# Products of scores and of weighted values added up by accumulating transposes instead of accumulating identity matmuls

## The chip, the cores and the metric

The kernel runs on one NeuronCore of a Trainium2 chip. The metric is the device time of one execution in microseconds (us). The engines are TensorE (PE in the profile, with PEld for its weight loads), VectorE (DVE), ScalarE (ACT), GpSimd (POOL) and SyncE (SP), which issues DMAs. PSUM is the memory that TensorE writes; here it is one tensor `ps` of 8 banks, each 128 partitions x 512 f32.

## The reference, cut to what matters

The layer has three parts on x of 128 tokens x 256: a cross attention over 2048 context tokens, a small attention in which every token attends over its own heads, and a mixture of 8 experts. The change touches the second part alone:

```
q = split(x @ Wq.T) * SCALE; k = split(x @ Wk.T)       # per token 32 sub-heads of 8 numbers
v = (x @ Wv.T)                                          # per token 16 heads of 16 numbers
att = einsum('bnqd,bnkd->bnqk', q, k)                   # per token a 32 x 32 table, a sum over d = 0..7
att = softmax(att)
diff = att[..., :16, :16] - lam * att[..., 16:, 16:]    # per token 16 x 16
out = einsum('bnah,bhnd->bnad', diff, v)                # per token a sum over 16 heads h
out = out * rsqrt(mean(out*out, over the 16 d) + EPS) * (1 - LAM_INIT)
x = x + out @ Wo.T + bo
```

## The kernel before, in words

The order of work is written out by hand: each engine has its own list of instructions, and semaphores tie them together. There is no loop over tiles in the part that matters here; the 128 tokens are the 128 partitions, and everything is done once.

**First part.** Cross attention, up to about 88 us, then its output projection and x1 (lines 768 to 827 on TensorE). Two matmuls of identity with `wo_s` (`open_sum`, L814) write a start value into banks 6 and 7, one while VectorE divides by the softmax sums (`normalise(1)`, L1042) and one while VectorE forms x1.

**Projections.** `project_split` (L640, six matmuls for each result) gives q (bank 4), k (bank 5), the last 96 columns of k once more for GpSimd (bank 2) and v (bank 1). ScalarE copies q to `qd` (L390), the part of k to `kd` (L393) and v to `vd` (L396). It then rounds weights of the experts (`gate_up_hi(5)`, L374, `down_hi(0)` and `down_hi(1)`, L380).

**Scores.** For each of 8 values of d and each half of the 32 query sub-heads there is a product of 128 x 512, outer product of q and k per token. VectorE makes 11 of the 16 (L1105) and GpSimd 5 (L539). Two of them go straight to PSUM. Two pairs on VectorE (`pair_of_products`, L1119) and two on GpSimd (L549) are added before they are handed on. TensorE adds what is left into bank 6 (half 0) and bank 7 (half 1) by matmuls with the identity as weights, `add_score` (L840): 10 of them, and each stands as two instructions of 512 columns in the trace, as every plain f32 matmul here does. Then `keep_clock(18)` (L646), 36 idle matmul instructions of 128 columns.

**Softmax.** VectorE takes the maximum (L1138, L1139), subtracts it (L1140), ScalarE takes the exponential (L403), VectorE sums and inverts (L1150, L1151) and forms `dif` with GpSimd (L553, L1155, L1159). GpSimd does `gate_up_lo(5)` (L515) between its products and its part of `dif`.

**Weighted values.** Eight products of 128 x 512, each for two heads: five on VectorE (L1165), three on GpSimd (L560). One pair and some halves are added on VectorE (L1178, L1182, L1183) and GpSimd (L567). TensorE adds blocks of 256 columns into bank 0, `add_heads` (L860): 11 matmuls, 22 instructions. The last raises `pv_done`.

**Norm of the heads.** After `pv_done` ScalarE squares (L409), VectorE sums over the 16 of each head (L1186), ScalarE takes the root (L412), VectorE inverts and scales (L1188, L1189), TensorE turns the result (L625), and projection, x2 and the experts follow. SP waits on `pv_done` before it loads the weights of experts 6 and 7.

A transpose (`nc.tensor.transpose`, `turn`) has the data as weights and the identity as moving operand; it stands as one instruction of 128 columns.

Of the kernel before, what the change touches and what calls it, by code (L numbers as in the profile page):

```python
# [24 lines left out]
ALU = mybir.AluOpType  # L25
ACT = mybir.ActivationFunctionType
AX = mybir.AxisListType
# [41 lines left out]
C_ALL = C_TRI + E * E  # L69


def constants():
# [13 lines left out]
    c[q, C_SEL + 32 * (q // 64) + q % 32] = 1.0  # L86
    c[:, C_TRI:C_TRI + E * E] = np.tril(np.ones((E, E)), -1).reshape(-1)
# [3 lines left out]
def perceiver_layer(nc, x, ctxT, mask2, cst, norm_w, wk, wv, wqg, wo, wqkv, wo2, bo, lams, wr, wgu, wdn, out):  # L91
    with ExitStack() as ctx:
# [32 lines left out]
        prod = [at(f"prod{i}", [P, 1024], 64 + 4 * i) for i in range(D2)]  # L125
        shifted = at("shifted", [P, SUB, SUB], 128)
# [37 lines left out]
        sq, ssq, rms = sb("sq", [P, NH, HD]), sb("ssq", [P, NH]), sb("rms", [P, NH])  # L164
# [33 lines left out]
        k_again, sums_open = sem("keys_for_pool_projected"), sem("score_sums_opened")  # L198
# [11 lines left out]
        sq_done = sem("square_done")  # L210
# [97 lines left out]
        def _(act):  # L308
# [88 lines left out]
            gate_up_hi(POOL_HI + 1)  # L397
            down_hi(0)
            down_hi(1)
            for half in range(2):  # L400
                act.wait_ge(shifted_ready, half + 1)
                rows = slice(half * NH, (half + 1) * NH)
                nc.scalar.activation(shifted[:, rows, :], shifted[:, rows, :], ACT.Exp).then_inc(sexp, 1)  # L403
# [5 lines left out]
            nc.scalar.activation(sq[:], ps[:, 0, 0:C].rearrange("p (h d) -> p h d", h=NH), ACT.Square,  # L409
                                 scale=rstd[:, 1:2]).then_inc(sq_done, 1)  # L410
            act.wait_ge(var_ready, 3)
            nc.scalar.activation(rms[:], ssq[:], ACT.Sqrt, bias=cs[:, C_EPS:C_EPS + 1],  # L412
                                 scale=1.0 / (HD * (1.0 - LAM_INIT) ** 2)).then_inc(root_kept, 1)
# [37 lines left out]
        def _(pool):  # L451
# [92 lines left out]
            product(1, 5).then_inc(pool_part, 1)  # L544
            for half in range(2):
                cols = slice(half * BANK, (half + 1) * BANK)
                link(product(half, 6))
                link(product(half, 7))
                nc.gpsimd.tensor_tensor(prod[6][:, cols], prod[6][:, cols], prod[7][:, cols], ALU.add).then_inc(pool_part, 1)  # L549
# [16 lines left out]
            link(weighted(14, prod[3][:, 0:BANK]))  # L566
            nc.gpsimd.tensor_tensor(prod[3][:, 0:C], prod[3][:, 0:C], prod[3][:, C:2 * C], ALU.add).then_inc(pool_pv, 1)  # L567
            down_lo(0)
            down_lo(1)
            pool.wait_ge(var_ready, 4)  # L570
# [11 lines left out]
        def _(pe):  # L582
# [229 lines left out]

            def open_sum(half):
                return nc.tensor.matmul(ps[:, 6 + half, :], ident, wo_s[:].rearrange("p k c -> p (k c)"), start=True,  # L814
                                        stop=False, skip_group_check=True)

            pe.wait_ge(w_split, 1)
            open_sum(0)
            turn_heads(1)
            keep_clock(3, 4)  # L820
            pe.wait_ge(oT_kept, 2)
            project_split(ps[:, 2, 0:C], oT_hi, oT_lo, wo_hi, wo_lo, slice(0, C), (oT_rest, 2)).then_inc(wo_done, 1)
            open_sum(1).then_inc(sums_open, 1)
            keep_clock(2)
# [13 lines left out]
            def add_score(half, sem, count, buf, last=False):  # L838
                pe.wait_ge(sem, count)
                return nc.tensor.matmul(ps[:, 6 + half, :], ident, prod[buf][:, half * BANK:(half + 1) * BANK],  # L840
                                        start=False, stop=last, skip_group_check=True)

            add_score(0, dve_part, 2, 1)
            add_score(0, dve_part, 3, 2)
            add_score(0, dve_part, 4, 5)
            pe.wait_ge(dve_part, 5)
            add_score(1, pool_part, 1, 5)
            add_score(1, dve_part, 6, 1)
            add_score(0, pool_part, 2, 6)
            add_score(0, dve_part, 7, 4, last=True).then_inc(s_done, 1)  # L850
            add_score(1, dve_part, 8, 3)
            add_score(1, dve_part, 9, 4)
            add_score(1, pool_part, 3, 6, last=True).then_inc(s_done, 1)
            keep_clock(18)

            def add_heads(sem, count, src, first=False, last=False):
                pe.wait_ge(sem, count)
                blocks = range(src.shape[-1] // C)
                for h in blocks:
                    ins = nc.tensor.matmul(ps[:, 0, 0:C], ident, src[:, h * C:(h + 1) * C],  # L860
                                           start=first and h == 0, stop=last and h == blocks[-1])
                return ins

            add_heads(pv_part, 1, prod[0][:, 0:BANK], first=True)
            add_heads(pv_part, 2, prod[0][:, BANK:2 * BANK])
            add_heads(pool_pv, 1, prod[2][:, 0:BANK])
            add_heads(pv_part, 3, prod[1][:, 0:BANK])
            add_heads(pool_pv, 2, prod[2][:, BANK:2 * BANK])
            add_heads(pv_part, 4, prod[1][:, BANK:BANK + C], last=True).then_inc(pv_done, 1)
            keep_clock(8, 3)  # L870
# [71 lines left out]
        def _(dve):  # L942
# [170 lines left out]
            def pair_of_products(half, d, bank):  # L1113
                own = part(half, d + 1)
                product(half, d, ps[:, bank, :]).then_inc(vchain, 1)
                product(half, d + 1, own).then_inc(vchain, 1)
                chain[0] += 2
# [166 lines left out]
```

## Time and profile before

| | |
|---|---|
| median of 3 runs | 164.11 us (163.57 to 164.98) |
| the profiled execution | 164.94 us |
| its span in the trace | 163.1 us |
| TensorE, VectorE, GpSimd, ScalarE busy | 95%, 67%, 70%, 54% of the span |

The span runs from the first to the last recorded instruction; the 1.8 us between it and the time of the execution lie around it. TensorE's 95% holds idle matmuls (`keep_clock`) and says little of the part that is changed: there the chain of waits has to be read.

### The profile page before, as it was taken

The numbers are of one execution on the slowest core, as the hardware profiler recorded it, in microseconds if no ns is written. First come the engines' busy times: TensorE is split into PE (matmuls) and PEld (weight loads), VectorE is DVE, ScalarE is ACT, GpSimd is POOL, SyncE is SP. The second block draws the span as 40 slices with busy tenths as digits, with TensorE's granted clock in tenths as the row PEclk, the third lists the DMA queues.
The fourth block names the chain that finished last, engine by engine and source line by source line (L and its number), as shares of the span: only waits on it lengthen the run. The fifth ranks groups of instructions, "written<-read, shape, count | busy, mean of one in ns | idle before, by whom it ended". The sixth has DMA issues, their size and how long they took to land.

```text
span 163.1 us, 3351 instructions
## 1 busy us (share of the span) xinstructions
PE 155.3 (95%) x1332; PEld 129.5 (79%) x1332; DVE 109.9 (67%) x189; ACT 88.4 (54%) x158; POOL 114.6 (70%) x77
## 2 busy tenths in 40 slices
PE   7995999999999999999999999997999999999993
PEld 7863799997878888888887784496898888888893
DVE  0695898778997868986614669799445645434452
ACT  3475534447758777768795347150151499433440
POOL 1033999959998019999996599988930079999900
PEclk9999999999999999999999999999999999999999
DMA  4994049999999599503407500000291684000000
GB/s 156 316 321 174 0 100 209 270 243 233 217 215 205 121 362 416 237 0 78 183 4 287 227 2 6 0 0 0 44 416 58 256 334 184 4 0 0 0 0 32
DMA packets 6595, 24.10 MB, mean 148 GB/s; under 512 B 1330, under 2 KB 2098, under 8 KB 4788
## 3 DMA queue, kind: packets, MB, share of 16 engines
q1 hardware_dynamic: 6292, 23.37, 46.5%
q10 hardware_dynamic: 288, 0.52, 1.0%
q8 instruction: 10, 0.16, 0.4%
q14 instruction: 5, 0.04, 0.1%
HBM read 17.47 MB, written 0.13 MB: 108 GB/s over the span
## 4 chain that ended last, share of the span: by engine, by line
PE 77%; DVE 11%; DMA 5%; SPq 3%; issue 2%; ACT 1%; DVEq 0%
PE ps L640 16%; PE ps L587 10%; PE ps L692 9%; PE ps L706 8%; PE ps L665 8%; PE ps L923 7%; PE ps L840 6%; DMA nw<-in_norm_w 5%; DVE part_max L1030 4%; PE ps L860 3%; PE ps L646 2%; PE ps L907 2%; SPq L238 2%; SPq L242 1%; PE ps L630 1%
## 5 line engine op out<-in xcount | busy, mean ns | idle before, releaser
L1030 DVE TENSOR_REDUCE part_max<-ps 128x1 f32<-128x1024 f32 x32 | 37.9, 1219 | 8.5 <-PE ps L665 8.4
L364 ACT ACTIVATE probs<-ps 128x512 f32<-128x512 f32 x64 | 35.2, 598 | 11.5 <-PE ps L692 11.1
L515 POOL TENSOR_TENSOR gate_up_lo<-gate_up,gate_up_hi 128x1024 fp32r<-128x1024 f32 x16 | 37.9, 2385 | 1.8 <-ACT gate_up_hi L374 1.4
L520 POOL TENSOR_TENSOR down_lo<-down,down_hi 128x1024 fp32r<-128x1024 f32 x8 | 18.9, 2397 | 9.0 <-ACT down_hi L380 9.0
L706 PE MATMUL ps<-probs,vals 128*32 128x128 f32 x512 | 17.3, 276 | 0.0
L1222 DVE SCALAR_TENSOR_TENSOR th<-th,ps 128x512 f32<-128x512 f32 x8 | 5.5, 688 | 15.0 <-ACT th L430 14.9
L706 PEld LDWEIGHTS ps<-probs,vals 128*32 128x32 f32 x512 | 13.0, 109 | 2.2
L526 POOL CAST gate_up_hi<-gate_up 128x1024 fp32r<-128x1024 f32 x8 | 8.1, 1040 | 8.0 <-DMA gate_up<-in_wgu 8.0
L430 ACT ACTIVATE th<-ps,half_rstd 128x512 f32<-128x512 f32 x8 | 5.5, 685 | 12.5 <-PE ps L640 12.5
L692 PE MATMUL ps<-qstack,kstack_a 98*128 98x256 f32 x64 | 11.6, 299 | 0.2 <-ACT vals L352 0.2
L646 PEld LDWEIGHTS ps<-cs 128*128 128x128 f32 x90 | 11.0, 192 | 1.0 <-issue 1.0
L692 PEld LDWEIGHTS ps<-qstack,kstack_a 98*128 98x128 f32 x64 | 9.6, 188 | 2.7 <-ACT probs L364 0.8
L646 PE MATMUL ps<-cs 128*128 128x128 f32 x90 | 11.3, 275 | 0.0
L692 PE MATMUL ps<-qstack,kstack_b 98*128 98x256 f32 x64 | 10.9, 299 | 0.0
L692 PEld LDWEIGHTS ps<-qstack,kstack_b 98*128 98x128 f32 x64 | 9.1, 188 | 2.0 <-ACT probs L364 0.8
L352 ACT ACTIVATE vals<-ps 128x256 f32<-128x256 f32 x16 | 6.1, 384 | 7.8 <-PE ps L587 7.8
L640 PE MATMUL ps<-gate_up_hi,x1T_hi 128*128 128x512 f32 x32 | 10.2, 399 | 0.0
L665 PE MATMUL ps<-kstack_a,qstack 98*128 98x512 f32 x32 | 9.7, 404 | 0.3 <-DVE part_max L1030 0.3
L640 PE MATMUL ps<-gate_up_hi,x1T_lo 128*128 128x512 f32 x32 | 10.0, 394 | 0.0
L640 PE MATMUL ps<-gate_up_lo,x1T_hi 128*128 128x512 f32 x32 | 9.9, 391 | 0.0
L471 POOL TENSOR_SCALAR kstack_b<-mask_u,cs 2x2048 fp32r<-2x2048 uint8 x4 | 8.2, 2056 | 2.1 <-PE ps L587 1.8
L840 PE MATMUL ps<-prod,cs 128*128 128x512 f32 x20 | 9.1, 602 | 0.1
(198 smaller groups left out, 349.2 us busy)
## 6 DMA issues: line engine op xcount, KB each, us to landing
gate_up<-in_wgu SPq DMA_DIRECT2D x8, 1024.0 KB, 5.9
down<-in_wdn SPq DMA_DIRECT2D x8, 512.0 KB, 4.5
kstack_a<-k_hi SPq DMA_DIRECT2D x8, 256.0 KB, 5.1
kstack_b<-k_hi SPq DMA_DIRECT2D x8, 256.0 KB, 5.8
ctx_raw<-in_ctxT SPq DMA_DIRECT2D x3, 512.0 KB, 6.5
kstack_a<-k_lo SPq DMA_DIRECT2D x4, 256.0 KB, 6.1
kstack_b<-k_lo SPq DMA_DIRECT2D x4, 256.0 KB, 6.2
wqkv_s<-in_wqkv SPq DMA_DIRECT2D x1, 768.0 KB, 7.7
```

Source lines behind the costliest of these rows:

```text
L364: nc.scalar.activation(probs[g % PT][:], ps[:, score_bank(g), :], ACT.Exp).then_inc(expd, 1)
L515: nc.gpsimd.tensor_tensor(gu_lo[e][:, kc, :], gu_w[e][:, kc, :], gu_hi[e][:, kc, :].bitcast(F32), ALU.subtract).then_inc(gu_lo_done, 1)
L520: nc.gpsimd.tensor_tensor(dn_lo[e][:], dn_w[e][:], dn_hi[e][:].bitcast(F32), ALU.subtract).then_inc(dn_lo_done, 1)
L587: last = nc.tensor.matmul(dst, a(kc), b(kc), start=(kc == 0 and n == 0), stop=(kc == KC - 1 and n == 2))
L640: last = nc.tensor.matmul(dst, a[:, kc, :], w[:, kc, cols], start=(n == 0 and kc == 0), stop=(n == 2 and kc == KC - 1))
L646: nc.tensor.matmul(ps[:, bank, 0:P], a, a, start=True, stop=True)
L665: last = nc.tensor.matmul(ps[:, 2 * (a % 2) + n, :], qstack[0:KROWS, p, j, :], stack(p)[0:KROWS, keys], start=True, stop=True)
L692: last = nc.tensor.matmul(ps[:, score_bank(g), n * 2 * T:(n + 1) * 2 * T], stack(p)[0:KROWS, kb * P:(kb + 1) * P], qstack[0:KROWS, p, :, : ...
L706: last = nc.tensor.matmul(ps[row:row + VW, *acc_place(p)], vals[:, kb, 2 * p + j, :], probs[g % PT][:, (2 * n + j) * T:(2 * n + j + 1) * T ...
L840: return nc.tensor.matmul(ps[:, 6 + half, :], ident, prod[buf][:, half * BANK:(half + 1) * BANK], start=False, stop=last, skip_group_check ...
L923: last = nc.tensor.matmul(ps[:, 0, 0:C], a[:, e % 2, ic * T:(ic + 1) * T], b[e][:, ic, :], start=(e == 0 and n == 0 and ic == 0), stop=(e ...
L1030: nc.vector.tensor_reduce(part_max[:, a:a + 1], ps[:, 2 * (a % 2):2 * (a % 2) + 2, :], AX.XY, ALU.max).then_inc(piece_max, 1)
```

## The change

- All 16 products of the scores go to SBUF and are handed to TensorE one by one; the sums of pairs on VectorE and GpSimd, the two products written to PSUM and the two `open_sum` matmuls are gone (`keep_clock(3, 4)` and `keep_clock(6)` stand where they were).
- `add_score` now adds a product by four accumulating transposes of 128 x 128: the product is the weights, the identity moves, and bank 6 or 7 collects the scores turned. ScalarE copies each half out in two pieces (`keep_turned_scores`), and TensorE turns it back by four transposes into bank 0 (half 0) or bank 2 (half 1), where VectorE's softmax reads it. The order of TensorE is all of half 0, four adds of half 1, half 0 back, the rest of half 1, half 1 back.
- In ScalarE's list the copy of half 0 stands ahead of `down_hi(0)` and `down_hi(1)`, that of half 1 behind them and ahead of both exponentials.
- The eight products of weighted values are handed on unadded, and `add_heads` adds each by four accumulating transposes into banks 6 and 7, where the result stands turned.
- The norm is made from the turned result: ScalarE squares each 128 x 128 half, TensorE multiplies the squares by a constant 128 x 8 matrix that sums over a head and holds the factors, ScalarE takes the root of that with `qscale` as scale. Beside it VectorE copies the halves and TensorE turns them back into bank 0.
- `keep_clock(18)` becomes `keep_clock(3, 4)` and `keep_clock(16, 4)`; `keep_clock(8, 3)` becomes `keep_clock(3, 3)` and `keep_clock(6, 3)`.

```diff
+C_HEAD = C_TRI + E * E
+C_ALL = C_HEAD + 8
...
+    c[q, C_HEAD + q // HD] = D2 ** 0.5 / (HD * (1.0 - LAM_INIT) ** 2)
...
+        sT = at("sT", [P, 2, 4, T], 148)
...
+            def keep_turned_scores(half):
+                act.wait_ge(sT_done, half + 1)
+                for n in range(2):
+                    nc.scalar.activation(sT[:, half, 2 * n:2 * n + 2, :],
+                                         ps[:, 6 + half, 2 * n * T:(2 * n + 2) * T].rearrange("p (c t) -> p c t", c=2),
+                                         ACT.Copy).then_inc(sT_kept, 1)
+
+            keep_turned_scores(0)
             down_hi(0)
             down_hi(1)
+            keep_turned_scores(1)
...
             act.wait_ge(pv_done, 1)
-            nc.scalar.activation(sq[:], ps[:, 0, 0:C].rearrange("p (h d) -> p h d", h=NH), ACT.Square,
-                                 scale=rstd[:, 1:2]).then_inc(sq_done, 1)
-            act.wait_ge(var_ready, 3)
-            nc.scalar.activation(rms[:], ssq[:], ACT.Sqrt, bias=cs[:, C_EPS:C_EPS + 1],
-                                 scale=1.0 / (HD * (1.0 - LAM_INIT) ** 2)).then_inc(root_kept, 1)
+            nc.scalar.activation(sq[:, 1, :], ps[:, 7, 0:T], ACT.Square).then_inc(sq_done, 1)
+            act.wait_ge(uT_kept, 1)
+            nc.scalar.activation(sq[:, 0, :], ps[:, 6, 0:T], ACT.Square).then_inc(sq_done, 1)
+            act.wait_ge(ssq_done, 1)
+            nc.scalar.activation(rms[:], ps[:, 4, 0:NH], ACT.Sqrt, bias=cs[:, C_EPS:C_EPS + 1],
+                                 scale=qscale[:, 0:1]).then_inc(root_kept, 1)
...
             pool.wait_ge(q2_kept, 2)
-            product(1, 5).then_inc(pool_part, 1)
-            for half in range(2):
-                cols = slice(half * BANK, (half + 1) * BANK)
-                link(product(half, 6))
-                link(product(half, 7))
-                nc.gpsimd.tensor_tensor(prod[6][:, cols], prod[6][:, cols], prod[7][:, cols], ALU.add).then_inc(pool_part, 1)
+            for half, d in ((0, 6), (0, 7), (1, 5), (1, 6), (1, 7)):
+                product(half, d).then_inc(pool_part, 1)
             gate_up_lo(5)
...
-            link(weighted(14, prod[3][:, 0:BANK]))
-            nc.gpsimd.tensor_tensor(prod[3][:, 0:C], prod[3][:, 0:C], prod[3][:, C:2 * C], ALU.add).then_inc(pool_pv, 1)
+            weighted(14, prod[3][:, 0:BANK]).then_inc(pool_pv, 1)
...
-            def open_sum(half):
-                return nc.tensor.matmul(ps[:, 6 + half, :], ident, wo_s[:].rearrange("p k c -> p (k c)"), start=True,
-                                        stop=False, skip_group_check=True)
-
-            pe.wait_ge(w_split, 1)
-            open_sum(0)
+            keep_clock(3, 4)
             turn_heads(1)
             keep_clock(3, 4)
+            pe.wait_ge(w_split, 1)
             pe.wait_ge(oT_kept, 2)
             project_split(ps[:, 2, 0:C], oT_hi, oT_lo, wo_hi, wo_lo, slice(0, C), (oT_rest, 2)).then_inc(wo_done, 1)
-            open_sum(1).then_inc(sums_open, 1)
-            keep_clock(2)
+            keep_clock(6)
...
-            def add_score(half, sem, count, buf, last=False):
+            def add_score(half, sem, count, d, first=False, last=False):
                 pe.wait_ge(sem, count)
-                return nc.tensor.matmul(ps[:, 6 + half, :], ident, prod[buf][:, half * BANK:(half + 1) * BANK],
-                                        start=False, stop=last, skip_group_check=True)
-
+                for c in range(4):
+                    ins = nc.tensor.matmul(ps[:, 6 + half, c * T:(c + 1) * T],
+                                           prod[d][:, half * BANK + c * P:half * BANK + (c + 1) * P], ident,
+                                           is_transpose=True, start=first and c == 0, stop=last and c == 3,
+                                           skip_group_check=True)
+                return ins
+
+            def turn_scores_back(half):
+                for n in range(2):
+                    pe.wait_ge(sT_kept, 2 * half + n + 1)
+                    for c in (2 * n, 2 * n + 1):
+                        last = nc.tensor.transpose(ps[:, 2 * half, c * P:(c + 1) * P], sT[:, half, c, :], ident)
+                last.then_inc(s_done, 1)
+
+            add_score(0, dve_part, 1, 0, first=True)
             add_score(0, dve_part, 2, 1)
             add_score(0, dve_part, 3, 2)
-            add_score(0, dve_part, 4, 5)
-            pe.wait_ge(dve_part, 5)
-            add_score(1, pool_part, 1, 5)
-            add_score(1, dve_part, 6, 1)
-            add_score(0, pool_part, 2, 6)
-            add_score(0, dve_part, 7, 4, last=True).then_inc(s_done, 1)
-            add_score(1, dve_part, 8, 3)
-            add_score(1, dve_part, 9, 4)
-            add_score(1, pool_part, 3, 6, last=True).then_inc(s_done, 1)
-            keep_clock(18)
+            add_score(0, pool_part, 1, 6)
+            add_score(0, dve_part, 4, 3)
+            add_score(0, dve_part, 5, 4)
+            add_score(0, pool_part, 2, 7)
+            add_score(0, dve_part, 6, 5, last=True).then_inc(sT_done, 1)
+            add_score(1, dve_part, 7, 0, first=True)
+            add_score(1, pool_part, 3, 5)
+            add_score(1, dve_part, 8, 1)
+            add_score(1, dve_part, 9, 2)
+            turn_scores_back(0)
+            add_score(1, pool_part, 4, 6)
+            add_score(1, dve_part, 10, 3)
+            add_score(1, dve_part, 11, 4)
+            add_score(1, pool_part, 5, 7, last=True).then_inc(sT_done, 1)
+            keep_clock(3, 4)
+            turn_scores_back(1)
+            keep_clock(16, 4)
 
             def add_heads(sem, count, src, first=False, last=False):
                 pe.wait_ge(sem, count)
-                blocks = range(src.shape[-1] // C)
-                for h in blocks:
-                    ins = nc.tensor.matmul(ps[:, 0, 0:C], ident, src[:, h * C:(h + 1) * C],
-                                           start=first and h == 0, stop=last and h == blocks[-1])
+                for h in range(2):
+                    for c in range(KC):
+                        ins = nc.tensor.matmul(ps[:, 6 + c, 0:T], src[:, h * C + c * P:h * C + (c + 1) * P], ident,
+                                               is_transpose=True, start=first and h == 0, stop=last and h == 1)
                 return ins
 
             add_heads(pv_part, 1, prod[0][:, 0:BANK], first=True)
+            add_heads(pool_pv, 1, prod[2][:, 0:BANK])
             add_heads(pv_part, 2, prod[0][:, BANK:2 * BANK])
-            add_heads(pool_pv, 1, prod[2][:, 0:BANK])
             add_heads(pv_part, 3, prod[1][:, 0:BANK])
             add_heads(pool_pv, 2, prod[2][:, BANK:2 * BANK])
-            add_heads(pv_part, 4, prod[1][:, BANK:BANK + C], last=True).then_inc(pv_done, 1)
-            keep_clock(8, 3)
+            add_heads(pv_part, 4, prod[1][:, BANK:2 * BANK])
+            add_heads(pv_part, 5, prod[4][:, 0:BANK])
+            add_heads(pool_pv, 3, prod[3][:, 0:BANK], last=True).then_inc(pv_done, 1)
+            keep_clock(3, 3)
+            for c in range(KC):
+                pe.wait_ge(uT_kept, c + 1)
+                last = nc.tensor.transpose(ps[:, 0, c * P:(c + 1) * P], uT[:, c, :], ident)
+            last.then_inc(u_turned, 1)
+            for c in (1, 0):
+                pe.wait_ge(sq_done, 2 - c)
+                last = nc.tensor.matmul(ps[:, 4, c * 8:(c + 1) * 8], sq[:, c, :], cs[:, C_HEAD:C_ALL], start=True, stop=True)
+            last.then_inc(ssq_done, 1)
+            keep_clock(6, 3)
             pe.wait_ge(o_ready, 3)
...
-            def pair_of_products(half, d, bank):
-                own = part(half, d + 1)
-                product(half, d, ps[:, bank, :]).then_inc(vchain, 1)
-                product(half, d + 1, own).then_inc(vchain, 1)
-                chain[0] += 2
-                dve.wait_ge(vchain, chain[0])
-                nc.vector.tensor_tensor(own, ps[:, bank, :], own, ALU.add).then_inc(dve_part, 1)
-
             def scores_products():
-                dve.wait_ge(sums_open, 1)
-                product(0, 0, ps[:, 6, :]).then_inc(dve_part, 1)
-                for d in (1, 2, 5):
-                    product(0, d, part(0, d)).then_inc(dve_part, 1)
-                product(1, 0, ps[:, 7, :]).then_inc(dve_part, 1)
-                product(1, 1, part(1, 1)).then_inc(dve_part, 1)
-                pair_of_products(0, 3, 3)
-                dve.wait_ge(q2_kept, 2)
-                pair_of_products(1, 2, 2)
-                product(1, 4, part(1, 4)).then_inc(dve_part, 1)
+                for half, n in ((0, 6), (1, 5)):
+                    for d in range(n):
+                        product(half, d, part(half, d)).then_inc(dve_part, 1)
 
             def softmax_shift(half):
                 rows = slice(half * NH, (half + 1) * NH)
-                sc = ps[:, 6 + half, :].rearrange("p (a k) -> p a k", k=SUB)
+                sc = ps[:, 2 * half, :].rearrange("p (a k) -> p a k", k=SUB)
...
-            own = prod[1][:, 0:BANK]
-            weighted(4, ps[:, 2, :]).then_inc(vchain, 1)
-            weighted(6, own).then_inc(vchain, 1)
-            chain[0] += 2
-            dve.wait_ge(vchain, chain[0])
-            nc.vector.tensor_tensor(own, ps[:, 2, :], own, ALU.add).then_inc(pv_part, 1)
-            own = prod[1][:, BANK:BANK + C]
-            link(weighted(8, ps[:, 3, :]))
-            dve.wait_ge(pool_pv, 3)
-            link(nc.vector.tensor_tensor(own, ps[:, 3, 0:C], prod[3][:, 0:C], ALU.add))
-            nc.vector.tensor_tensor(own, ps[:, 3, C:2 * C], own, ALU.add).then_inc(pv_part, 1)
-
+            weighted(4, prod[1][:, 0:BANK]).then_inc(pv_part, 1)
+            weighted(6, prod[1][:, BANK:2 * BANK]).then_inc(pv_part, 1)
+            weighted(8, prod[4][:, 0:BANK]).then_inc(pv_part, 1)
+
+            dve.wait_ge(pv_done, 1)
+            nc.vector.tensor_copy(uT[:, 0, :], ps[:, 6, 0:T]).then_inc(uT_kept, 1)
             dve.wait_ge(sq_done, 1)
-            nc.vector.tensor_reduce(ssq[:], sq[:], AX.X, ALU.add).then_inc(var_ready, 1)
+            nc.vector.tensor_copy(uT[:, 1, :], ps[:, 7, 0:T]).then_inc(uT_kept, 1)
+            dve.wait_ge(u_turned, 1)
             dve.wait_ge(root_kept, 1)
```

## Rows read from the trace of the kernel before

**Rows 1.** The page: span, and TensorE's granted clock in 40 slices.

```profile
span 163.1 us, 3351 instructions
...
PEclk9999999999999999999999999999999999999999
```

**Rows 2.** Chain of waits in order of time: start us, us, what.

```profile
96.79 9.09 PE ps L840 x20
...
105.90 0.71 DVE ps L1138
...
111.15 5.08 PE ps L860 x22
...
116.25 0.48 ACT sq L409
...
117.21 0.32 ACT rms L412
...
117.84 0.49 DVE o L1189
...
118.38 0.44 PE ps L625 x2
```

**Rows 3.** Timelines of TensorE, short stretches: start us, us, engine, line, operation.

```profile
96.46 0.28 PE L640 MATMUL ps<-wqkv_hi,x1T_lo 128*128 128x256 f32 x1
...
97.75 3.17 PE L840 MATMUL ps<-prod,cs 128*128 128x512 f32 x7
...
105.70 4.18 PE L646 MATMUL ps<-cs 128*128 128x128 f32 x36
...
19.81 1.04 PE L756 MATMUL ps<-cs,q_tok 128*96 128x128 f32 x8
...
136.57 0.60 PE L907 MATMUL ps<-cs,th 128*128 128x128 f32 x4
...
123.63 0.59 PE L888 MATMUL ps<-wr_s,x1T_lo 128*128 128x8 f32 x4
...
0.99 3.57 PE L646 MATMUL ps<-warm 128*128 128x128 f32 x15 [0.99 <-POOL power L460]
...
91.02 1.02 PE L814 MATMUL ps<-wo_s,cs 128*128 128x512 f32 x2
```

**Rows 4.** Timelines of VectorE: products of the scores, weighted values, last addition.

```profile
95.45 0.70 DVE L1105 TENSOR_TENSOR ps<-qd,ps 128x512 f32<-128x512 f32 x1 [1.18 <-PE ps L640]
...
96.06 1.88 DVE L1105 TENSOR_TENSOR prod<-qd,ps 128x512 f32<-128x512 f32 x3
...
110.41 1.28 DVE L1165 TENSOR_TENSOR prod<-dif,ps 128x512 f32<-128x512 f32 x2
...
115.04 0.42 DVE L1183 TENSOR_TENSOR prod<-ps,prod 128x256 f32<-128x256 f32 x1
```

**Rows 5.** Timelines of GpSimd between 96 and 114 us.

```profile
96.42 3.18 POOL L539 TENSOR_TENSOR prod<-qd,kd 128x512 f32<-128x512 f32 x3
...
104.38 4.67 POOL L515 TENSOR_TENSOR gate_up_lo<-gate_up,gate_up_hi 128x1024 fp32r<-128x1024 f32 x2
...
109.00 0.63 POOL L553 TENSOR_TENSOR dif<-shifted,srec 128x256 f32<-128x256 f32 x1
...
110.45 3.22 POOL L560 TENSOR_TENSOR prod<-dif,vd 128x512 f32<-128x512 f32 x3 [0.82 <-DVE dif L1159]
```

**Rows 6.** Timelines of ScalarE, and copies of 128 x 128 out of PSUM.

```profile
96.78 0.38 ACT L396 ACTIVATE vd<-ps 128x256 f32<-128x256 f32 x1 [0.53 <-PE ps L640]
...
97.06 1.99 ACT L374 ACTIVATE gate_up_hi<-gate_up 128x1024 fp32r<-128x1024 f32 x2
...
98.95 1.99 ACT L380 ACTIVATE down_hi<-down 128x1024 fp32r<-128x1024 f32 x2
...
87.77 0.28 ACT L358 ACTIVATE oT_hi<-ps 128x128 fp32r<-128x128 f32 x1 [1.19 <-PE ps L776]
...
87.54 0.29 DVE L1074 COPY acc_s<-ps 128x128 f32<-128x128 f32 x1 [0.75 <-PE ps L706]
```

More of the change, by code:

```diff
@@ L68 @@
 C_TRI = C_SEL + 64
-C_ALL = C_TRI + E * E
+C_HEAD = C_TRI + E * E
+C_ALL = C_HEAD + 8
 def constants():
@@ L163, in perceiver_layer @@
         lsum, lexp, nlam = sb("lsum", [P, 2]), sb("lexp", [P, 2]), sb("nlam", [P, 1])
-        sq, ssq, rms = sb("sq", [P, NH, HD]), sb("ssq", [P, NH]), sb("rms", [P, NH])
+        sq, uT, rms = sb("sq", [P, KC, T]), sb("uT", [P, KC, T]), sb("rms", [P, NH])
         x2 = sb("x2", [P, C])
@@ L197, in perceiver_layer @@
         oT_ready, oT_kept, wo_done = sem("oT_ready"), sem("oT_kept"), sem("wo_done")
-        k_again, sums_open = sem("keys_for_pool_projected"), sem("score_sums_opened")
+        k_again = sem("keys_for_pool_projected")
+        sT_done, sT_kept = sem("turned_scores_done"), sem("turned_scores_kept")
         qkv_done, q2_kept, v2_kept = sem("qkv_done"), sem("q2_kept"), sem("v2_kept")
@@ L209, in perceiver_layer @@
         root_kept = sem("root_kept")
-        sq_done = sem("square_done")
+        sq_done, uT_kept, ssq_done, u_turned = sem("square_done"), sem("uT_kept"), sem("sum_of_squares"), sem("u_turned")
         logit_done, lg_ready, lex_done = sem("logits_done"), sem("logits_ready"), sem("logits_exp")
@@ L565, in _ @@
             weighted(12, prod[2][:, BANK:2 * BANK]).then_inc(pool_pv, 1)
-            link(weighted(14, prod[3][:, 0:BANK]))
-            nc.gpsimd.tensor_tensor(prod[3][:, 0:C], prod[3][:, 0:C], prod[3][:, C:2 * C], ALU.add).then_inc(pool_pv, 1)
+            weighted(14, prod[3][:, 0:BANK]).then_inc(pool_pv, 1)
             down_lo(0)
             down_lo(1)
-            pool.wait_ge(var_ready, 4)
+            pool.wait_ge(var_ready, 3)
             root(2, msq[:, 1:2], 1.0, LN_EPS)
@@ L1209, in _ @@
             link(nc.vector.tensor_tensor(rk2[:], other, mine, ALU.is_equal))
-            link(nc.vector.tensor_tensor(rk2[:], rk2[:], cs[:, C_TRI:C_ALL].rearrange("p (i j) -> p i j", i=E), ALU.mult))
+            link(nc.vector.tensor_tensor(rk2[:], rk2[:], cs[:, C_TRI:C_HEAD].rearrange("p (i j) -> p i j", i=E), ALU.mult))
             link(nc.vector.tensor_tensor(rk[:], rk[:], rk2[:], ALU.add))
```

## The prediction

> **What bounds the kernel now.** I read the page first: TensorE is granted its full clock in all 40 slices [rows 1]. Then the chain of waits. From 96.79 to 118.38 us it runs through the changed code in five steps [rows 2]: 9.09 us of TensorE adding score products; softmax on VectorE from 105.90; TensorE adding weighted values from 111.15; the norm of the heads from 116.25 (square, sum, root, inverse and scale); the turn of the result at 118.38. Nothing else decides there, so time taken out of these steps is gained, if no other engine is then late.
>
> Then the timelines. TensorE pays two instructions for each add, 20 in 9.09 us, and seven in a row take 3.17 us: about 0.44 each, 0.88 an add [rows 2, 3]. VectorE makes a product every 0.60 us (three in 1.88, the last lasting 0.69) [rows 4], GpSimd one every 1.06 (three in 3.18) [rows 5]. So 16 products could be there at 102.2; what is on the chain is mainly TensorE.
>
> **Prices.** Eight transposes in a row take 1.04 us and four take 0.60 [rows 3]: 0.11 each, the last lasting 0.27. As 68 of them multiply the rounding, I take 0.109. Four move a 128 x 512 product: 0.44 against 0.88. No transpose in this trace adds to what is in PSUM. The bound below is 0.11, that above is 0.22, twice that, what a plain f32 matmul of 128 columns costs in its two instructions (36 of them in 4.18 us [rows 3]). I take 0.11: it is the same instruction, and the plain matmuls that add in L840 pay by columns as those do that don't add (0.44 for 512, 0.12 for 128).
>
> **Before the scores.** The two start values go (1.02 us each [rows 3]); 6 and 12 idle instructions take their place, of 0.12 each, the extra ones 0.7 and about 1.0 us. Both lie beside VectorE's work on the softmax sums and on x1. Price 0 while they do; uncovered, some tenths.
>
> **Scores.** The first add waited for the second product, 96.79; now it needs the first, ready at 96.15 [rows 4], so it follows the last projection, 96.46 + 0.11 = 96.57 [rows 3]. VectorE's 11 products end at 95.45 + 10 x 0.60 + 0.69 = 102.14, GpSimd's five at 96.42 + 5 x 1.06 = 101.7; in the order of the adds none is late. TensorE then runs without a gap: 64 transposes and the four that turn half 0 back, 68 x 0.109 = 7.41, to 103.98; the last result is there 0.2 later (0.27 + 0.04 for the handoff - 0.11), 104.18. Turning half 0 back needs ScalarE's two copies. Half 0 is summed at 100.2; ScalarE has been free since 98.95 + 0.1 [rows 6], its copies of 128 x 256 take 0.38 and the second starts 0.28 after the first [rows 6], so they are there at 100.9, and TensorE wants them at 101.8: hidden. Behind them the two `down_hi` (1.99 [rows 6]) end at 102.8, 1.4 us before half 1 is summed: hidden too; without that slack they would cost up to 1.04, one of them.
>
> The way back of half 1 lies open: two copies, 0.28 + 0.38 = 0.66, then two transposes on an idle engine, 0.44 by the pair at 118.38 [rows 2], and two handoffs of 0.04: 104.18 + 0.66 + 0.52 = 105.36. VectorE began at 105.90. **Scores: -0.54.** `keep_clock(3, 4)` (0.7) ends at 104.65, ahead of the copies. Half 0's maximum starts earlier, at 102.4, but its exponential is queued behind ScalarE's copies, until 104.9; it is wanted only once VectorE is through with half 1's maximum and subtraction, some 1.6 us after 105.36.
>
> **Softmax.** 105.90 to 110.41 holds VectorE and one exponential and is unchanged. GpSimd is rid of two additions and of its queue: `gate_up_lo(5)` started at 104.38 and its part of `dif` waited until 109.00 [rows 5]; now 101.7 + 4.67 = 106.4, in time. `keep_clock(16, 4)`, 32 x 0.12 = 3.8, ends 0.4 us earlier against the softmax than 36 did. Price 0.
>
> **Weighted values.** From VectorE's first product to the square it takes 110.41 to 116.25 = 5.84 [rows 2, 4]; the last addition ends at 115.46 [rows 4]. Now: first product and handoff 0.74, first add from idle 0.49 (0.16 + 3 x 0.109), seven more at 0.436 = 3.05, last result 0.20: 4.48. The producers end at 4 x 0.60 + 0.69 = 3.1 (VectorE) and 0.04 + 3.22 = 3.26 (GpSimd [rows 5]), ahead of TensorE, which wants the last at 3.8. **-1.36.**
>
> **Norm of the heads.** From `pv_done` to the root it took 117.21 - 116.25 = 0.96 [rows 2]. Now: a copy on VectorE beside the first square (0.29, 0.28 [rows 6]), handoff, the other copy beside the other square, 0.29 more: 0.66. Then the second half is turned back, 0.14 until the next instruction, and four matmul instructions of 8 columns (four take 0.59 [rows 3]), and a handoff: 1.47. From the root to the turn 1.17 stays. **+0.51.** The idle matmuls there: 6 end 0.5 after `pv_done`, when the first copy has been ready for 0.2, and 12 end just at the turn. Bounds: 0.3 if the matmuls overlap the turning, 0.9 if each handoff costs 0.1 more.
>
> **After that.** Everything to the end hangs on this chain: SP's loads at `pv_done` start 1.9 us earlier, and GpSimd's `down_lo` too. I move it by the sum.
>
> **Sum.** -0.54 - 1.36 + 0.51 = -1.4. The profiled execution: 164.94 - 1.4 = 163.5 (span 163.1 - 1.4 = 161.7 [rows 1]). It lies 0.8 above the median of the three runs, so against that: 164.11 - 1.4 = **162.7**.
>
> **Rivals.**
> - *The clock falls* (slower). In the kernel now every long stretch of TensorE is plain matmuls; its longest run of transposes I found is eight [rows 3]. The change makes 7.4 us of nothing else, and 3.5 more. If that doesn't hold the upper of the two levels (2.4 against 1.2 GHz), from some point each takes twice as long. The price of the lower pace: 15 idle instructions at the start take 3.57 us, 0.23 each, against 0.12 later [rows 3], though the page shows the full clock for both. A fall halfway through the scores gives 34 x 0.109 = +3.7 and, if the idle matmuls bring it back under the softmax, 162.7 + 3.7 = 166.4; if it lasts through the 32 transposes of the weighted values, also +3.5 there and 1.6 on the idle matmuls, 171.5. It decides from 13 slow transposes on (13 x 0.109 = 1.4). Against it: eight in a row kept their 0.11, and they stream 128 columns as an idle matmul instruction does. Chance 0.13. The Trainium skill has this as a rule ("TensorE: Matmul & The Clock Gate", Part 4): the full clock "doesn't engage for transpose-mode". It measures about 275 ns for a transpose there; the trace has 0.27 us for one at the end of a row too, but with the full clock granted, so that the duration speaks for neither level. By the rule the time would be 166.4 or more, by the rows 162.7.
> - *Weight loads behind waits* (no change). So far TensorE's weights were the identity and could be loaded ahead of a wait; now they are the product itself. If each of the 24 adds loses 0.05 to 0.1, that is 1.2 to 2.4, and the time is 163.9 to 165.1. For it: the first transpose after an idle stretch costs some 0.17 in place of 0.11 (the pair at 118.38, 0.44 - 0.27 [rows 2, 3]). Against it: the data are there before TensorE comes to them, by the sum above, and in the row at 136.57 four transposes behind a wait that was over took no longer. Chance 0.20.
> - *More gain.* The norm costs nothing extra, or its copies overlap better: 161.9 to 162.2. Chance 0.04.
> - My case: 0.63, with a range of its own from 162.0 to 163.3 (the prices 0.107 to 0.115, the norm 0.3 to 0.9, and half a microsecond between runs).
>
> **How the numbers follow.** A measurement here tells about 1% from no change, 1.64 us; 162.7 is 1.4 below. Of my case 0.31 lies beyond 1%, 0.32 within. The clock gives slower 0.12, same 0.01; the weight loads faster 0.01, same 0.17, slower 0.02; more gain, faster 0.04. Faster 0.36, same 0.50, slower 0.14. The range 161.7 to 164.8 takes in the first case and most of the second and leaves out the clock (0.12) and some 0.06 at the ends.
>
> **What would show it.** Right: TensorE's group of score transposes lasts about 7.4 us with a start every 0.11; `pv_done` work begins 1.9 us earlier; from the first square to the turn of the result 2.6 us; the first slices after that unchanged but for the shift. Wrong: transposes at 0.22; a gap before each add's weight load; a fall in the granted clock between 97 and 114 us; ScalarE still in `down_hi` when half 1 is summed; TensorE in idle matmuls when the products of the weighted values or the turned copies are ready.

## The result, and the profile after

The changed kernel took 162.83 us (median of 14 runs, 162.28 to 163.38), the kernel before 163.57 us beside it (14 runs): ratio 0.9937, 95% interval 0.9913 to 0.9961, about 1.0 us less (the two medians themselves lie 0.74 apart). Forecast were 1.4 us less, 162.7 us. When the same two kernels were run again later it was 163.04 against 164.16, ratio 0.9928 (0.9897 to 0.9959). That 162.83 comes so close to 162.7 is in part luck: the forecast took 1.4 from a median of 164.11, and the kernel before took 163.57 this time.

The page of the changed kernel, span and granted clock, for [rows 1]:

```profile
span 160.9 us, 3513 instructions
...
PEclk9999999999999999999999999999999999999999
```

The span is 2.2 us shorter than that of the trace before, which is more than the ratio gives. The first product of the scores starts at 94.37 here and started at 95.45 there. Ahead of it the change touches only start values and idle matmuls of TensorE, and these are not the reason: in the twelve traces taken since it lay between 94.0 and 96.2, for the kernel before alone at 95.45 and 96.21, and in heads_only and before_shifted, which have the start values too, at 93.99 and 94.01. The two profiled executions of the kernel before, 164.94 and 165.70 us, differ by what lies ahead of this product and by nothing else. So I compare stretches, not spans: from one event of the chain to the next they repeat within 0.03 us in every trace of a kernel.

The chain of waits of the changed kernel in order of time (start us, us, what), for [rows 2]:

```profile
95.63 5.26 PE ps L845 x48
100.89 0.44 PE ps L855 x4
101.33 1.75 PE ps L845 x16
103.07 0.67 PE ps L656 x6
103.74 0.53 PE ps L855 x4
...
104.30 0.71 DVE ps L1157
...
108.65 0.70 DVE prod L1184
...
109.40 3.74 PE ps L883 x32
...
113.81 0.35 PE ps L898 x2
114.16 0.35 PE ps L902 x4
114.50 1.44 PE ps L656 x12
115.94 0.33 PE ps L635 x2
```

The five steps of before are there again. TensorE's two sums take 7.45 and 3.74 us in place of 9.09 and 5.08, and between the last score transpose (103.07) and the softmax (104.30) stands the new way through ScalarE and back. The chain names idle matmuls (L656) in places where ScalarE or VectorE is really waited for; a chain that follows TensorE's queue can't tell these apart.

By stretches, in us. "Predicted" is what the sum said of each.

| stretch | before, 2 traces | predicted | after, 2 traces |
|---|---|---|---|
| first product to the maximum of half 1 | 10.45 | 9.91 | 9.93 |
| to the first weighted value | 4.51, 4.54 | 4.51 | 4.36 |
| to the first square | 5.85 | 4.48 | 4.52 |
| to the turn of the result | 2.13 | 2.64 | 2.67 |
| first gate-up matmul to the last addition | 38.34, 38.33 | 38.34 | 38.62 |
| sum of the five | 61.28 | 59.88 | 60.10 |

-1.18 us, and 1 - 1.18/164 = 0.9928. What the table leaves out doesn't move: from the turn of the result to the first gate-up matmul of the experts it takes 3.85 and 3.84 us before and 3.84 after, and from the first turn ahead of the output projection (L776, now L786) to the first product 8.04 and 8.03 before and 8.08 and 8.09 after, so that the idle matmuls in place of the start values were rightly priced at about nothing.

### The profile page after: what moved, and what is told of

The parts are those of the page before. It is cut to its first block, busy times and chain, and to the rows that moved or that the text cites. A ratio compares the mean times of both kernels' runs of the same rounds, so it can differ in the third digit from the quotient of the medians.

```text
span 160.9 us, 3513 instructions
## 1 busy us (share of the span) xinstructions
PE 154.2 (96%) x1414; PEld 135.6 (84%) x1414; DVE 106.3 (66%) x185; ACT 89.8 (56%) x163; POOL 111.6 (69%) x74
## 4 chain that ended last, share of the span: by engine, by line
PE 72%; DMA 10%; SPq 9%; DVE 5%; issue 1%; ACT 0%; DVEq 0%
PE ps L650 17%; PE ps L702 11%; PE ps L716 10%; PE ps L957 7%; PE ps L675 7%; DMA kstack_a<-k_lo 6%; PE ps L845 4%; DMA nw<-in_norm_w 4%; SPq L265 4%; PE ps L656 4%; SPq L242 4%; PE ps L883 2%; PE ps L941 2%; PE ps L597 2%; PE ps L640 1%; SPq L246 1%
## 5 line engine op out<-in xcount | busy, mean ns | idle before, releaser
L656 PE MATMUL ps<-cs 128*128 128x128 f32 x108 | 14.0, 276 | 0.0
L656 PEld LDWEIGHTS ps<-cs 128*128 128x128 f32 x108 | 13.0, 192 | 0.0
L675 PE MATMUL ps<-kstack_b,qstack 98*128 98x512 f32 x32 | 8.7, 394 | 0.0
```

What stands on the lines that cost most here:

```text
L656: nc.tensor.matmul(ps[:, bank, 0:P], a, a, start=True, stop=True)
L675: last = nc.tensor.matmul(ps[:, 2 * (a % 2) + n, :], qstack[0:KROWS, p, j, :], stack(p)[0:KROWS, keys], start=True, stop=True)
```

## The experiments

All times are against the kernel before on the same chip. Stretches are read from each run's trace. The edits shown are cut to their main lines, and are against the changed kernel where nothing else is said.

**The change again**, for a second trace.

> The changed kernel once more, for its time on the same chip as the next three and for a second trace. Theory (the chain through the changed part is 1.46 us shorter in the trace: scores -0.52, softmax -0.16, weighted values -1.32, norm +0.54, and nothing outside it moves): ratio to the kernel before 0.991 (-1.46 us), from the first product to the turn of the result 21.5 us. Rival (part of it is given back in the experts, where the first pair of traces shows 45.06 us after the turn against 44.72): ratio 0.993 (-1.1 us), and from the turn to the end 45.1 us again.

Ratio 0.9928, first product to the turn 21.48 us (21.5 by the theory of its expectation), turn to the last addition 42.46 as in the first trace after, against 42.18 and 42.17 in those before. The rival's point holds: 0.28 us comes back in the experts, every time.

**One half of the change at a time.** Each kernel takes one part of the new code and leaves the other as it was.

scores_only takes back what the change did behind the softmax:

```diff
-            add_heads(pool_pv, 3, prod[3][:, 0:BANK], last=True).then_inc(pv_done, 1)
-            keep_clock(3, 3)
...
+            add_heads(pv_part, 4, prod[1][:, BANK:BANK + C], last=True).then_inc(pv_done, 1)
+            keep_clock(8, 3)
```

> The scores are added as in the changed kernel, the weighted values and the norm as in the kernel before. Theory: -0.5 us in the scores and -0.16 in the softmax, so ratio 0.996; GpSimd's and VectorE's sums come back in the weighted values, 5.84 us from the first product to the square, and the norm takes 2.13. Rival (the whole gain comes from the shorter way of the scores to the softmax, the rest is noise): ratio 0.993, the same as the whole change.

heads_only has that part new and the scores old, with the start values back:

```diff
+            add_score(1, pool_part, 3, 6, last=True).then_inc(s_done, 1)
+            keep_clock(18)
...
-            add_score(1, pool_part, 5, 7, last=True).then_inc(sT_done, 1)
-            keep_clock(3, 4)
-            turn_scores_back(1)
-            keep_clock(16, 4)
```

> The weighted values and the norm as in the changed kernel, the scores as in the kernel before, the two start values of the sums back too. Theory: -1.32 in the weighted values and +0.54 in the norm, -0.8 us in all, ratio 0.995. Rival (the norm's extra handoffs eat the gain of the weighted values when the scores are unchanged): ratio 0.999 to 1.000.

scores_only: ratio 0.9983 (0.9950 to 1.0016), stretches 9.93, 4.36, 5.86, 2.14. heads_only: 0.9992 (0.9958 to 1.0025), stretches 10.45, 4.54, 4.52, 2.67. Each stretch has its new value where its part is new and its old value elsewhere, so nothing is exchanged between the two parts. The ratios alone would have told neither from no change. Both have 38.60 and 38.61 in the experts.

**Where the softmax's 0.15 us comes from.** It goes with the scores. The two parts of `dif` in the timeline of heads_only, then in that of the changed kernel:

```profile
107.58 0.62 POOL L556 TENSOR_TENSOR dif<-shifted,srec 128x256 f32<-128x256 f32 x1
107.82 0.66 DVE L1168 SCALAR_TENSOR_TENSOR dif<-shifted,nlam,srec 128x256 f32<-128x256 f32 x1
```

```profile
106.89 0.62 POOL L564 TENSOR_TENSOR dif<-shifted,srec 128x256 f32<-128x256 f32 x1 [1.82 <-DVE srec L1170]
...
107.68 0.48 DVE L1174 SCALAR_TENSOR_TENSOR dif<-shifted,nlam,srec 128x256 f32<-128x256 f32 x1
```

In heads_only GpSimd comes late from `gate_up_lo(5)`, its part runs beside VectorE's, and VectorE's takes 0.66 us. In the changed kernel GpSimd is through at 107.51, before VectorE starts at 107.68, and the same instruction takes 0.48. The prediction had seen GpSimd come earlier [rows 5] and gave it no price, as nobody waits for it. That the two engines are in each other's way in SBUF fits, and the other traces with the old scores bear it out: where the two parts overlap by 0.35 us (before), 0.36 (before_shifted), 0.38 (heads_only) and 0.39 (before_again), VectorE's takes 0.63, 0.65, 0.66 and 0.67, and each time it ends 0.28 or 0.29 us after GpSimd's, as if it had waited for it. But no run varied this alone.

**Do transposes hold the clock?** One run makes every idle matmul in the stretch a transpose; another takes 32 idle matmuls out of the changed kernel.

```diff
+            def keep_turning(n, bank):
+                for _ in range(2 * n):
+                    nc.tensor.transpose(ps[:, bank, 0:P], ident, ident)
...
-            keep_clock(3, 4)
+            keep_turning(3, 4)
             turn_scores_back(1)
-            keep_clock(16, 4)
+            keep_turning(16, 4)
...
-            keep_clock(3, 3)
+            keep_turning(3, 3)
...
-            keep_clock(6, 3)
+            keep_turning(6, 3)
```

> The changed kernel with every idle matmul between the first score add and the turn of the result (56 instructions) made a transpose of the identity into the same bank. So TensorE executes transposes and nothing else, but for four matmul instructions of 8 columns, for 20 us. Theory (transposes hold the upper clock as plain matmuls do): every transpose 0.109 us, granted clock full, ratio to the kernel before 0.991 as the changed kernel. Rival (the rule that transposes don't count as busy for the clock, and the idle matmuls of the changed kernel save it): transposes of 0.21 us from some point, granted clock at one half in part of the stretch, 2 to 6 us longer, ratio 1.00 to 1.03.

Ratio 0.9938 (0.9893 to 0.9982), all stretches as in the changed kernel. TensorE's timeline:

```profile
95.65 5.42 PE L845 MATMUL ps<-cs,prod 128*128 128x128 f32 x48
100.90 0.60 PE L855 MATMUL ps<-cs,sT 128*128 128x128 f32 x4
101.34 1.91 PE L845 MATMUL ps<-cs,prod 128*128 128x128 f32 x16
103.09 0.82 PE L860 MATMUL ps<-cs 128*128 128x128 f32 x6
103.74 0.70 PE L855 MATMUL ps<-cs,sT 128*128 128x128 f32 x4
104.28 3.66 PE L860 MATMUL ps<-cs 128*128 128x128 f32 x32
```

Here L860 is the transposes of the identity. From 95.65 on there are 110 transposes, and the 68 of the scores take 7.44 us, 0.109 each. The granted clock stays at 1.00 through all of them, as the stretches of this run show (window: length, then busy time and instructions of PE, PEld, DVE, ACT and POOL, granted clock, DMA share, GB/s):

```profile
99.00:104.00 5.00, 5.00 (x47) 4.87 (x46) 3.77 (x7) 3.26 (x7) 5.00 (x4) 1.00 0.00 2
104.00:109.00 5.00, 3.93 (x36) 3.69 (x34) 4.28 (x10) 2.58 (x4) 1.99 (x3) 1.00 0.00 0
```

```diff
             turn_scores_back(1)
-            keep_clock(16, 4)
```

> The changed kernel without the 32 idle matmul instructions behind the turn of half 1: TensorE stands still for 5.3 us, from 104.1 to 109.4 on the scale of the first trace after. It shows what a fall of the clock looks like here and costs. Theory (a pause of that length lowers the clock): the transposes of the weighted values take 0.21 in place of 0.109 us at first, granted clock at one half there, +1.5 to +3.5 us, ratio to the kernel before 1.00 to 1.01. Rival (it doesn't fall): 0.109 throughout and 0.991.

Ratio 1.0033 (0.9996 to 1.0069). The square comes 6.87 us after the first weighted value, not 4.52: +2.35. Stretches of this run, in the same form, and TensorE's timeline in three windows that overlap at their edges (the 32 transposes of the weighted values):

```profile
104.20:109.60 5.40, 0.29 (x3) 0.05 (x1) 4.83 (x11) 2.43 (x4) 2.40 (x3) 0.83 0.00 0
109.60:112.00 2.40, 2.37 (x11) 2.37 (x12) 2.37 (x4) 0.00 (x0) 2.40 (x3) 0.50 0.00 0
112.00:114.00 2.00, 2.00 (x12) 2.00 (x11) 0.00 (x0) 0.00 (x0) 2.00 (x2) 0.50 0.04 8
114.00:115.00 1.00, 1.00 (x8) 1.00 (x7) 0.00 (x0) 0.00 (x0) 1.00 (x2) 0.73 0.00 0
115.00:116.00 1.00, 1.00 (x11) 1.00 (x10) 0.24 (x1) 0.24 (x1) 1.00 (x1) 1.00 0.00 0
```

```profile
109.63 3.25 PE L882 MATMUL ps<-cs,prod 128*128 128x128 f32 x14 [5.14 <-DVE prod L1183]
112.25 2.82 PE L882 MATMUL ps<-cs,prod 128*128 128x128 f32 x14
114.57 1.15 PE L882 MATMUL ps<-cs,prod 128*128 128x128 f32 x9
```

TensorE stands still for 5.1 us, the granted clock falls to one half (1.2 GHz), and the first 14 transposes start 0.22 us apart ((3.25 - 0.42) / 13, where one lasts 0.42). Between 114 and 115 us the clock comes back, and the last nine are 0.11 apart. What brought it back was transposes alone: between the pause and 115.5 TensorE executed nothing else. In turns_for_idle nothing but transposes kept it up from 95.65 to 107.94 us, where this pause of 5.1 us was enough to drop it. So a transpose of f32 counts for the clock here. The sentence of the Trainium skill weighed ahead ("TensorE: Matmul & The Clock Gate", Part 4), that the full clock doesn't engage for transposes, is contradicted for f32 by both runs; the transposes that the page measured are of bf16, which no run here has. The duration that it gives, about 275 ns, is here that of one transpose at the upper level (0.27 us; at the lower it is 0.42), so it is no sign of the lower one.

The 2.35 us are those of the traced execution. Of the ten, this one and five others have a mean granted clock of 0.977 to 0.979 and took 164.32 to 165.47 us; the other four have 0.989 or 0.990 and took 164.16 to 164.53. So the fall costs less in some executions, and the ratio shows less than 2.35 us.

**What slows the experts.** The table of constants grew by 8 columns, and every tile declared behind it starts 32 bytes later, x1T, which is the weights operand of the gate-up matmuls, among them. First the kernel before once more, to see whether its 38.34 was the exception; then the kernel before with nothing but the 8 columns.

> The kernel before once more, for a second trace. From the first gate-up matmul of the experts to the last addition the first trace before shows 38.34 us, and all five traces of changed kernels 38.60 to 38.62. Theory (something in the changed kernels slows the experts): 38.3 us again. Rival (that one trace is the exception): 38.6 us, and the first product of the scores starts at 94.0 to 94.6, not at 95.45.

38.33 us again.

```diff
-C_ALL = C_TRI + E * E
+C_END = C_TRI + E * E
+C_ALL = C_END + 8
...
```

This edit is against the kernel before.

> The kernel before with 8 unused columns added to its table of constants, nothing else. Theory (place of x1T): the experts take 38.61 us in place of 38.33, ratio 1.0017, too small for the time to tell. Rival: 38.33.

Ratio 1.0017 (0.9988 to 1.0045), and the experts take 38.62. First gate-up matmul and last addition in both, timelines of TensorE and VectorE, the kernel before first:

```profile
122.23 0.50 PE L640 MATMUL ps<-gate_up_hi,x1T_hi 128*128 128x512 f32 x1
...
160.56 0.42 DVE L1237 TENSOR_TENSOR x<-x,ps 128x256 f32<-128x256 f32 x1 [1.06 <-PE ps L923]
```

```profile
120.81 0.50 PE L641 MATMUL ps<-gate_up_hi,x1T_hi 128*128 128x512 f32 x1
...
159.43 0.42 DVE L1238 TENSOR_TENSOR x<-x,ps 128x256 f32<-128x256 f32 x1 [1.06 <-PE ps L924]
```

160.56 - 122.23 = 38.33, 159.43 - 120.81 = 38.62. Eight columns that nobody reads cost 0.29 us. The groups of the gate-up matmuls (mean ns of one behind the busy time), before and then before_shifted, say where:

```profile
L640 PE MATMUL ps<-gate_up_hi,x1T_hi 128*128 128x512 f32 x32 | 10.2, 399 | 0.0
L640 PE MATMUL ps<-gate_up_hi,x1T_lo 128*128 128x512 f32 x32 | 10.0, 394 | 0.0
L640 PE MATMUL ps<-gate_up_lo,x1T_hi 128*128 128x512 f32 x32 | 9.9, 391 | 0.0
```

```profile
L641 PE MATMUL ps<-gate_up_hi,x1T_hi 128*128 128x512 f32 x32 | 10.3, 402 | 0.0
L641 PE MATMUL ps<-gate_up_hi,x1T_lo 128*128 128x512 f32 x32 | 10.1, 397 | 0.0
L641 PE MATMUL ps<-gate_up_lo,x1T_hi 128*128 128x512 f32 x32 | 10.0, 394 | 0.0
```

96 of them, 3 ns longer each, are the 0.29 us. The changed kernel has 402, 397 and 395. SP's loads, which start earlier in the changed kernel and could have been the cause too, are left where they were by before_shifted, so they are not needed for it.

Then two ways to mend it, by the idea that x1T ought to start at a multiple of 64 bytes, which it was taken to do in the kernel before (no trace shows addresses).

```diff
-C_ALL = C_HEAD + 8
+C_ALL = C_HEAD + 16
...
```

> The changed kernel with 8 more unused columns in the table of constants. The change made that table 32 bytes longer, so every tile behind it, the weights x1T of the experts among them, starts 32 bytes later and no longer at a multiple of 64; with 32 bytes more they stand at multiples of 64 again. Theory (the place of x1T costs 4 ns in each of the experts' gate-up matmuls, 232 in place of 228): the experts take 38.33 us as in both traces before, not 38.61, and the time falls by 0.28 us, ratio to the kernel before 0.9915. Rival (something else in the changed kernels slows the experts, such as the earlier loads): 38.61 again.

```diff
+        pad = sb("pad", [P, 8])
         x1T_hi, x1T_lo = sb("x1T_hi", [P, KC, T], F32R), sb("x1T_lo", [P, KC, T], F32R)
```

> The changed kernel with a pad of 32 bytes put just ahead of x1T: the table of constants, the key, value and output weights and oT stay where the change put them, x1T and what lies behind it return to multiples of 64. Theory (it is x1T): 38.33 us for the experts. Rival (it is another tile, such as the constants that the transposes read): 38.61.

Both failed: 38.65 and 38.66 us, and aligned has 402, 397 and 396 ns. The ratio of aligned is 0.992 (0.9888 to 0.9952), as without it. x1T lies 64 bytes behind its old place in both, so it stands to multiples of 64 as it did in the kernel before, and is slow all the same. So the place of the tiles is shown as the cause (before_shifted changes nothing else, but for 32 bytes more per partition in one load of the first part), the multiple of 64 is not it, and which tile, or which distance between two tiles, is left open.

**The norm's order.** In the norm TensorE turned both halves back ahead of the sums of squares, though only the last step needs the values.

```diff
-            keep_clock(3, 3)
...
+            keep_clock(2, 3)
...
+            sum_squares(1)
+            turn_values(0)
+            sum_squares(0).then_inc(ssq_done, 1)
+            turn_values(1).then_inc(u_turned, 1)
```

> The changed kernel with the norm's order alone changed: TensorE sums the squares of half 1, turns half 0, sums the squares of half 0 and turns half 1 last. Theory (the way from the square to the turn is a chain of copy, copy, sum, root, and the turns stood in it): 2.38 us in place of 2.67, -0.29 us, as the trace with both edits shows. Rival (in that trace the gain came with the other edit): 2.67. The time itself will hardly tell 0.3 us.

2.38 us in place of 2.67; ratio 0.9882 (0.9813 to 0.9950), from four runs, too wide to tell 0.3 us. The edit took two of the six idle instructions as well. TensorE's timeline of this run:

```profile
113.94 0.61 PE L656 MATMUL ps<-cs 128*128 128x128 f32 x4
114.48 0.39 PE L899 MATMUL ps<-cs,sq 128*128 128x8 f32 x2
```

The first sum starts when its squares are there; behind six idle instructions it would have started at 113.94 + 6 x 0.11 = 114.60, by estimate 0.12 later, and what follows with it. So of the norm's +0.54, 0.29 was the order and the idle instructions together, some 0.1 of it the latter; no run took them apart.

**A better version.** The same order of the norm, again with two idle instructions fewer, and GpSimd adds its last pair, so that TensorE has 15 products of scores to add and not 16.

```diff
-            for half, d in ((0, 6), (0, 7), (1, 5), (1, 6), (1, 7)):
+            for half, d in ((0, 6), (0, 7), (1, 5)):
                 product(half, d).then_inc(pool_part, 1)
+            link(product(1, 6))
+            link(product(1, 7))
+            nc.gpsimd.tensor_tensor(prod[6][:, BANK:], prod[6][:, BANK:], prod[7][:, BANK:], ALU.add).then_inc(pool_part, 1)
...
```

> The changed kernel with two edits. GpSimd adds its last two products of half 1 before it hands them on (1.27 us, behind which its next work has 1.8 us to spare), so TensorE has 60 transposes in place of 64 on the scores; and in the norm TensorE sums the squares of each half as soon as they are there and turns the last half of the values behind them. Theory (TensorE's count of transposes bounds the scores, and the order in the norm costs 0.16 to 0.25 us): -0.44 and -0.25, that is -0.7 us against the changed kernel, ratio to the kernel before 0.987. Rival (the sum on GpSimd comes too late, at 101.8 on the scale of the first trace after, and TensorE waits for it): first term 0 and ratio 0.990.

Ratio 0.9873 (0.9836 to 0.9911), 162.04 us. Timelines of TensorE, GpSimd and VectorE:

```profile
100.45 1.28 POOL L563 TENSOR_TENSOR prod<-prod,prod 128x512 f32<-128x512 f32 x1
...
101.00 1.47 PE L848 MATMUL ps<-cs,prod 128*128 128x128 f32 x12
...
103.70 0.70 DVE L1164 TENSOR_REDUCE ps<-ps 128x16 f32<-128x512 f32 x1 [0.86 <-PE ps L858]
```

GpSimd's sum is there at 101.73, TensorE takes it behind two others and its 12 transposes run without a gap ((1.47 - 0.27) / 11 = 0.109). The scores take 9.50 us in place of 9.93: four transposes fewer are 0.43 us. So TensorE's count of transposes was the bound, and one of the sums that the change removed is worth putting back where an engine has time for it.

mix_aligned is this kernel with 8 more unused columns.

> The kernel with both edits (GpSimd's sum of its last pair, the norm's order) and the 8 columns. Theory (the three gains add up): scores 9.50, norm 2.38, experts 38.33 us, that is 2.46 us less than the kernel before in these stretches with the softmax and the weighted values, ratio 0.985. Rival (the alignment's gain is taken back elsewhere): ratio 0.987 as without it.

Ratio 0.9858 (0.9814 to 0.9901), stretches 9.50, 4.36, 4.52, 2.38, but 38.66 in the experts. The place again gave nothing; the two ratios lie within each other's intervals.

## Why the prediction was right, and where not

- *Prices.* A transpose that adds to PSUM costs what one that doesn't costs: 0.109 us, the lower bound.
- *Scores.* -0.54 predicted, -0.52 measured. The 68 transposes took 7.44 us (predicted 7.41), and from ScalarE's first copy of half 1 (103.11) to the maximum (104.30) it took 1.19 (1.18). ScalarE's copies of half 0 and the two `down_hi` were hidden as said: it waited 1.38 us for half 1.

```profile
99.18 0.66 ACT L406 ACTIVATE sT<-ps 128x256 f32<-128x256 f32 x2 [1.23 <-PE ps L845]
99.72 2.01 ACT L384 ACTIVATE down_hi<-down 128x1024 fp32r<-128x1024 f32 x2
103.11 0.66 ACT L406 ACTIVATE sT<-ps 128x256 f32<-128x256 f32 x2 [1.38 <-PE ps L845]
```

- *Weighted values.* -1.36 predicted, -1.33 measured; TensorE never waited after the first product.
- *Norm.* +0.51 predicted, +0.54 measured, and the chain of copy, copy, sum, root is the one described. One sign named for being wrong did show in small: TensorE was in idle matmuls until 113.64, when the first copy had been there since about 113.50, 0.14 us by estimate. The rows:

```profile
113.17 0.29 DVE L1197 COPY uT<-ps 128x128 f32<-128x128 f32 x1 [1.44 <-PE ps L883]
113.48 0.29 DVE L1199 COPY uT<-ps 128x128 f32<-128x128 f32 x1
...
113.64 0.51 PE L898 MATMUL ps<-cs,uT 128*128 128x128 f32 x2
113.99 0.51 PE L902 MATMUL ps<-cs,sq 128*128 128x8 f32 x4
...
114.54 0.36 ACT L427 ACTIVATE rms<-ps,cs,qscale 128x16 f32<-128x16 f32 x1 [0.77 <-PE ps L902]
```

- *Softmax*, priced at 0: -0.15. *After that*, "I move it by the sum": this step failed, by +0.28 in the experts. Together they make -1.18 of -1.4. Only the second was a loss, and no view of the profile before shows it: it came with 8 columns of a table that the argument passed over.
- *Rivals.* The clock didn't fall, and turns_for_idle shows that it was in no danger from transposes. Weight loads behind waits cost next to nothing: the 68 transposes of the scores, 18 waits among them, took 0.03 us more than 68 times 0.109. The time alone would not have told the forecast from this rival so clearly, as the range of 161.7 to 164.8 holds the one and most of the other; the stretches do. More gain was there to be had, by the norm's order, but not in this kernel.

## What to carry to other kernels

Where TensorE's count of instructions bounds a sum, adding by accumulating transposes of plain f32 tiles halves TensorE's time, and turning back costs copies, transposes and two handoffs at the end (1.19 us for the scores here; a handoff, from one engine's end to the start of the one that waits, is 0.04); keep the sums that an engine with spare time can make. In a chain of small steps, order the matmuls by what the last reader needs first. And compare a small gain by stretches of the chain: here they repeat within 0.03 us, while runs differ by 1 us, and a tile added or made longer moves all that lie behind it, which here took back a fifth of the gain, in a part of the kernel that nobody had touched.

## What the runs showed of the hardware

- An f32 transpose of 128 x 128 that accumulates in PSUM: 0.109 us in a row at the upper clock, 0.22 at the lower, and a run of them alone brought the clock back up (no_idle16).
- A pause of TensorE of 5.1 us dropped the clock and cost 2.35 us in the traced execution; one of 1.6 us in the changed kernel, ahead of the first weighted value, did not drop it.
- Moving tiles by 32 bytes made the gate-up matmuls of 512 columns 3 ns longer; at 64 bytes from the old place they stayed so.
- A VectorE instruction of 128 x 256 with operands in SBUF took 0.48 us alone and 0.63 to 0.67 with a GpSimd instruction of 128 x 256 beside it for 0.35 to 0.39 us, and then ended 0.28 or 0.29 us after that one; that the one slows the other is the likely reading, not a shown one.
